# Attention over 64 graphs: TensorE's row transposes and Wh products issued ahead of the score and attended products of a slot

**Profiler page.** The page is one execution under the profiler, slowest core; times in us unless marked ns, Lnnn a source line. Parts: engine busy times, 40 slices in busy tenths (PEclk is TensorE's granted clock), DMA queues, the critical chain, the costliest instruction groups (busy, mean ns, idle before and its releaser), DMA issues.

```text
span 4240.2 us, 105762 instructions
## 1 busy us (share of the span) xinstructions
PE 4194.0 (99%) x36304; PEld 4145.6 (98%) x36304; DVE 4179.0 (99%) x8667; ACT 3735.7 (88%) x5314; POOL 3416.2 (81%) x2532
## 2 busy tenths in 40 slices
PE   8999989999999999999999999999999999999999
PEld 7999978999999999999999999999999999999999
DVE  8999988999999999999999999999999999999999
ACT  7999989888888888888888888888888888888887
POOL 2222229998888899988888899988888999888887
PEclk9999989999999999999999999999999999999999
DMA  2222231000000020000000010000000100000001
GB/s 74 85 87 84 87 116 36 0 0 0 0 0 0 0 79 0 0 0 0 0 0 0 25 54 0 0 0 0 0 0 0 40 0 0 0 0 0 0 0 40
DMA packets 87708, 85.55 MB, mean 20 GB/s; under 512 B 4721, under 2 KB 87537, under 8 KB 87665
## 3 DMA queue, kind: packets, MB, share of 16 engines
q1 hardware_dynamic: 87664, 85.08, 6.3%
HBM read 51.51 MB, written 33.55 MB: 20 GB/s over the span
## 4 chain that ended last, share of the span: by engine, by line
PE 86%; DVE 9%; issue 4%; ACT 1%; DVEq 1%; DMA 0%; SPq 0%; ACTq 0%
PE ps L538 62%; PE ps L557 20%; DVE x_sb L825 3%; PE ps L570 3%; DVE x_sb L851 2%; DVE xn L869 1%; DVE g_st L890 1%; DVE x_st L882 1%; PE ps L486 1%; ACT state L650 0%; DVE nmx L849 0%; PE ps L520 0%; DVE sd L857 0%; DVE neg_mx L825 0%; DVE rcp L836 0%
## 5 line engine op out<-in xcount | busy, mean ns | idle before, releaser
L391 POOL TENSOR_TENSOR state<-state,th 128x1024 f32<-128x1024 f32 x936 | 2235.3, 2410 | 8.0 <-ACT th L698 8.0
L538 PE MATMUL ps<-w_hi,g_hi 128*128 128x256 f32 x7680 | 2208.3, 288 | 0.0
L538 PE MATMUL ps<-w_lo,g_hi 128*128 128x256 f32 x7680 | 2126.2, 277 | 0.0
L538 PE MATMUL ps<-w_hi,g_lo 128*128 128x256 f32 x7680 | 2124.3, 277 | 0.0
L921 DVE SCALAR_TENSOR_TENSOR state<-ps,rstd,c_bc 128x256 f32<-128x256 f32 x3712 | 1539.0, 476 | 0.0
L538 PEld LDWEIGHTS ps<-w_lo,g_hi 128*128 128x128 f32 x7680 | 1447.9, 189 | 0.0
L538 PEld LDWEIGHTS ps<-w_hi,g_hi 128*128 128x128 f32 x7680 | 1443.2, 188 | 0.0
L538 PEld LDWEIGHTS ps<-w_hi,g_lo 128*128 128x128 f32 x7680 | 1442.6, 188 | 0.0
L680 ACT ACTIVATE g_hi<-ps 128x1024 fp32r<-128x1024 f32 x960 | 989.9, 1031 | 443.0 <-PE ps L557 440.4
L911 DVE BATCH_NORM_STATS2 st<-state 128x6 f32<-128x512 f32 x1920 | 1277.8, 709 | 6.4 <-ACT state L685 6.4
L557 PE MATMUL ps<-ident,state 128*128 128x128 f32 x7680 | 998.2, 273 | 14.8 <-ACT state L685 14.8
(11 more groups left out here) (88 smaller groups left out, 2537.7 us busy)
## 6 DMA issues: line engine op xcount, KB each, us to landing
xn<-in_x SPq DMA_DIRECT2D x128, 256.0 KB, 2.6
x_scratch<-xn SPq DMA_DIRECT2D x64, 256.0 KB, 2.2
x_sb<-x_scratch SPq DMA_DIRECT2D x32, 512.0 KB, 7.8
out<-x_sb SPq DMA_DIRECT2D x32, 512.0 KB, 2.9
gw<-in_L_gnn_W SPq DMA_DIRECT2D x1, 256.0 KB, 2.8
xn<-in_L_gnn_a SPq DMA_DIRECT2D x1, 256.0 KB, 4.8
xn<-in_adj SPq DMA_DIRECT2D x1, 256.0 KB, 5.0
w_raw<-in_L_ffn_W SPq DMA_DIRECT2D x1, 256.0 KB, 4.4
```

What stands on the lines that cost most here:

```text
L391: nc.gpsimd.tensor_tensor(state[:, j], rows, th[:, j % TR], ALU.add).then_inc(f_u, 1)
L538: last = nc.tensor.matmul(ps[:, q + t // 2, t % 2 * C:(t % 2 + 1) * C], g[:, r, t, c], w[:, c], start=(c == 0 and n == 0), stop=(c == CB - ...
```

**Old kernel.**

| what | value |
|---|---|
| median of 3 runs (lowest to highest) | 4241.84 us (4236.8 to 4242.8) |
| the profiled execution, its span | 4242.13 us, 4240.2 us |
| busy in 400 to 500 us: PE, PEld, DVE, ACT | 100.00, 92.61, 98.38, 98.22 us |
| granted clock in 400 to 500 us | 1.00 |
| granted clock in 600 to 640 us (PE busy 23.50 us) | 0.67 |
| slots in 200 to 600 us (L851, one each) | 87 |

**Computes.**

```python
# x: (64, 256, 256); 4 heads of 64; adj: (256, 256)
def gnn(h, adj, W, a):                       # h = layernorm(x)
    Wh = (h @ W).reshape(B, N, 4, 64)
    s_src = einsum('bnhd,hd->bnh', Wh, a[:, :64])
    s_dst = einsum('bnhd,hd->bnh', Wh, a[:, 64:])
    e = s_src[:, :, None, :] + s_dst[:, None, :, :]
    e = where(e > 0, e, 0.2 * e)
    e = where(adj != 0, e, -inf)
    alpha = nan_to_num(softmax(e, axis=2))
    return elu(einsum('bijh,bjhd->bihd', alpha, Wh).reshape(B, N, 256))

x = x + gnn(layernorm(x), adj, W, a)
# then: 30 steps of h + 0.01 tanh(h), silu, layernorm, h @ W.T + b, added to x
```

**Change tried.** TensorE's two blocks for the coming graphs change their place in the list of a slot. The transposes of the input rows (even slots) stood after the attended product and now stand behind the transposes of the probabilities. The product Wh (odd slots) stood last, behind the transposes of the score terms, and now also stands behind the transposes of the probabilities, ahead of scores and attended product. The transposes of the score terms remain behind the attended product. Waits, operands and the other engines' lists are the same.

```diff
                     last.then_inc(s_te, 1)
+                if live(-6) and j % 2 == 0:
+                    g = (j + 6) // 2
+                    r = g % 2
+                    pe.wait_ge(s_xin[r], 16 * (2 * k + g // 2 + 1))
+                    freed(pe, s_rh, k * GBODY + g - 1)
+                    for c in range(CB):
+                        for i in range(NB):
+                            last = nc.tensor.transpose(ps_t[:, c * N + i * P:c * N + (i + 1) * P],
+                                                       xin[:, r, i, c * P:(c + 1) * P], ident[:])
+                    last.then_inc(s_hnp, 1)
+                if live(-5) and j % 2 == 1:
+                    g = (j + 5) // 2
+                    r = g % 2
+                    pe.wait_ge(s_hnt, k * GBODY + g + 1)
+                    freed(pe, s_sdl, k * GBODY + g)
+                    for i in range(NB):
+                        for c in range(CB):
+                            last = nc.tensor.matmul(ps_wh[:, i], hnt[:, r, c, i * P:(i + 1) * P], gw[:, c],
+                                                    start=(c == 0), stop=(c == CB - 1))
+                    last.then_inc(s_wh, 1)
                 if live(-1):
...
                     last.then_inc(s_o, 1)
-                if live(-6) and j % 2 == 0:
...
-                    last.then_inc(s_hnp, 1)
                 if live(-3) and j % 2 == 1:
...
                     last.then_inc(s_lrp, 1)
-                if live(-5) and j % 2 == 1:
...
-                    last.then_inc(s_wh, 1)
```

**Forecast.** A wait loop through L857, Wh, scores, attended product, transposes and ScalarE was summed to 11.9 us a pair, 12.0 likelier; against 9.28, 2.7 us over about 62 pairs gives some 168 us: 4412 us, between 4385 and 4445.

**Effect.** New time over old: 1.0407, so slower.

The changed kernel took 4410.34 us (median, 4409.76 to 4413.68) against 4239.78 us of the kernel before on the same chip: a ratio of 1.0407, with a 95% interval of 1.0394 to 1.042. The profiled execution took 4410.8 us, its span is 4408.9 us.

A forecast was written before the change was run, and what follows sets the result against it.

The forecast's parts named there:

- TensorE's order costs nothing before the change: Attention stage: TensorE is just behind VectorE and ScalarE (both about 98% busy), its wait at the scores small.
- Wh waits for L857: TensorE's odd slots: moved Wh, and all groups now behind it, wait until L857, almost the end of VectorE's slot, reads `ps_wh`.
- The other side: L857 wait met early as TensorE falls a slot behind; earlier transposes remove ScalarE's small waits: about 4230 us; faster 0.03.
- The loop of 11.9 us: Attention stage: summed wait loop from L857's end to its next end, 11.9 us a pair against 9.28; 12.0 called likelier.
- TensorE's terms: TensorE's loop parts: Wh until next group 1.78 us, scores 0.56, attended product about 1.73, four transposes about 0.6.
- The loop closes through ScalarE: ScalarE works from the start of L626 to the end of L615, 6.69 us, then VectorE's L857 takes 0.35.
- VectorE's own list: VectorE's work with its wait for the attended product: nearly as long as the 11.9 us loop, making 12.0 likelier.
- The hand-over from L857 to Wh: One of four hand-overs between engines in the loop, each taken as about 0.05 us.
- About 62 pairs of 2.7 us: Attention stage: each of about 62 pairs loses 2.7 us, some 168 us, none given back by the later stage.
- The upper end: 4445 us: longer hand-overs, or a clock falling for a while in TensorE's new gaps, as to 0.67 at 600 to 640 us.

**Why the prediction was right.**

Predicted were 4412 us, measured were 4410.34 us, 171 us more than before. A pair below is two slots, an even and an odd one, which is one graph. The main cause of the loss is the wait of the product Wh for VectorE's L857, which reads the one buffer `ps_wh` near the end of the same odd slot, with scores, attended product and the transposes of the score terms behind it in TensorE's list. With that product moved alone, and 16 more transposes in each pair of slots that kept TensorE's clock at 1.00, the kernel took 4399.63 us, 161 us more than the 4238.67 us of the kernel before beside it. With the product in front of the same groups but one group later, where L857 had been done for 1.78 us, it took 4237.81 us, no more than before.

- **TensorE's order costs nothing before the change, and the amount of work stays.** Right: with the transposes of the input rows moved alone the kernel took 4239.81 us, so there was nothing to gain, and the busy time of PE was 4194.0 and is 4202.7 us.
- **Wh waits for L857, VectorE then for the scores, ScalarE's L626 for the transposed score terms that it copies.** Right: 1.48, 2.40 and 3.02 us in one pair of the trace. The Trainium skill, page "Trainium Architecture — The Big Picture", section "Inside one NeuronCore", says that each engine has its own stream of instructions and meets the others only through semaphores. The trace agrees: one wait in TensorE's stream held two engines that wait only for groups standing behind it.
- **The other side: the wait for L857 is met early, near 4230 us.** It did not come: from 200 to 600 us TensorE waited there in 34 pairs, 51.3 us in total.
- **The loop of 11.9 us, with 12.0 the likelier pair.** The pair in the trace was 11.90 us, the mean of all 11.84, and that of the pairs at full clock 11.86. TensorE's terms held: Wh until the next group 410.56 - 408.90 = 1.66 us (1.78 was taken), scores 0.67 (0.56), attended product 412.96 - 411.23 = 1.73 (1.73), the transposes of the score terms 0.60 (0.6).
- **The loop closes through ScalarE, from L626 to the end of L615, its last step ahead of L857, 6.69 us.** This step was off. From the start of L626 at 413.60 to the end of L615 at 419.90 it was 6.30 us after the change, and L857 began only at 420.30. With the measured terms the path through ScalarE comes to 0.15 + 1.66 + 0.67 + 1.73 + 0.64 + 6.30 + 0.35 = 11.50 us; the sum of 11.9 met the pair because this term was taken 0.39 us too long, which is luck. What closed the loop was VectorE's own list, which the prediction named as nearly as long but did not add up: 4.50 us from the end of L857 at 408.75 to the start of the reciprocal at 413.25, and 7.40 from there to the end of L857 at 420.65. The hand-over from L857 to Wh was 0.15 us, not 0.05.
- **About 62 pairs of 2.7 us, nothing given back.** 63.5 pairs grew by a mean of 2.68 us, 170.5 us in all. The prediction took a pair before of 9.28 us where the mean was 9.16, and one after of 12.0 where it was 11.84; the two nearly cancel, so that it came within 2 us is luck as well. The stage behind was 4.4 us shorter, but not because of the loss: with the transposes of the input rows moved alone, where nothing was lost, it was 4.9 us shorter.
- **The upper end: a clock that falls in TensorE's new gaps.** This was closer than the prediction saw. In the whole change the clock fell in 3 of the 58 pairs from the 4th to the 61st, and each took 13.4 to 13.5 us instead of 11.7 to 12.0. With the product moved alone, TensorE waited 2.7 us in one piece, the clock fell in 51 of 58 pairs, and the kernel took 4481.55 us, beyond the upper end; its 7 pairs at full clock took 11.86 us, as in the whole change. So the transposes of the input rows, which alone changed nothing (4239.81 us), are worth 71 us here, and through the clock: with them moved too the waits were 1.48 and about 1.0 us, in two places.

The chain of waits after the change, a stretch of it in order of time (start, length, what), shows a second path of nearly the same length. TensorE's attended product (L508) is followed by VectorE's reciprocal, and then come, within one slot, ScalarE's L628 (it copies the transposed score terms for the four heads), the moved transposes of input rows (L474), scores (L496), attended product and the reciprocal that waits for them. L485 is Wh:

```profile
399.56 1.74 PE ps L508 x16
401.33 0.19 DVE rcp L836
...
402.76 0.81 ACT rh L628 x2
...
403.71 0.63 PE ps L474 x4
404.33 0.47 PE ps L496 x4
404.81 1.74 PE ps L508 x16
406.58 0.20 DVE rcp L836
...
408.54 0.23 DVE sd L857
...
408.90 2.02 PE ps L485 x8
```

In the next pair the chain stays on VectorE from 411.76 to 420.65 us. Taking the first path away brings nothing: with the transposes of the input rows back in their old place a pair at full clock still takes 11.86 us.

**What to carry to other kernels.**

Before a group is moved forward in an in-order list, look for the wait that it carries (here, for the reader of a buffer that exists once) and ask when the trace shows it met; everything behind the group inherits it. If it is met late, sum the loop: from the reader's end through the moved group and all that now stands behind it, to the engine that waits for that, and through its list to the reader again. Add up every path that can close it, not one alone. Then look at TensorE's clock pair by pair and not as a mean: sorting the pairs by it separates what the waits cost from what the clock costs. Here a new wait of 1.5 to 2.7 us in each pair was enough to lower it in some of them; what decides in which of them these runs do not show.

**What the runs showed of the hardware.**

TensorE's clock fell at waits inside a steady loop, and with it the loop grew. With the product Wh alone moved ahead of the scores, behind 3.00 us with 0.35 us of work, it was granted 0.64 and then 0.50 (1.2 GHz), and was back at 0.99 in the attended product; four matmuls of scores took 1.43 us there and 0.83 us at 1.00. With the product between scores and attended product, behind 3.40 us with 1.60 us of work, it fell to 0.54.

Of 58 pairs the clock fell in 51 with one wait of about 2.7 us, in 35 with waits of 0.40 and 1.44 us close together, and in 3 with waits of 1.0 to 1.1 and 1.5 us further apart (the whole change). Pairs with the same waits went either way: in the whole change Wh took 2.02 us behind a wait of 1.48 us in one pair, and 3.67 us behind one of 1.51 us in another. A pair in which it fell took 1.6 to 1.7 us more.

With the product alone moved ahead of the scores, issuing 16 redundant transposes in each pair, while TensorE would have waited, made the kernel 82 us faster, 4399.63 against 4481.55 us, and the clock then fell in none of the 58 pairs. The Trainium skill, page "TensorE: Matmul & The Clock Gate", section "What's actually happening", says that the throttled clock is the default state and that activity releases it, with levels of 1.2 and 2.4 GHz. The traces agree in both levels, 0.50 and 1.00, and in what filling the wait did.
